# Staggering the load and the rounding of the expert weights in an attention and mixture-of-experts kernel

### What is the reference?

```python
x = x + attention(layernorm(x), W)          # scores kept from the diagonal upward; zero scores masked
x = x + experts(layernorm(x), macro_w, micro_w, gate_w, up_w, down_w)

# attention: q, k, v = split(xn @ W); softmax(masked(q @ k.T / sqrt(128))) @ v
# experts:
macro = sigmoid(xf @ macro_w)                # 4 groups, the best one is taken
micro = sigmoid(einsum('td,gde->tge', xf, micro_w))   # 2 experts in a group, both taken
w = ...                                      # normalised products of the scores, per token and expert
h = silu(einsum('td,edf->tef', xf, gate_w)) * einsum('td,edf->tef', xf, up_w)
out = einsum('te,tef,efd->td', w, h, down_w)
```

### What was edited?

SyncE issued three batches of x, the whole of the expert weights (12 transfers, 3 MB) and three small transfers of padding rows, and only then batch three of x. Now it issues the three batches and the weights of group zero alone, and then, behind each further batch of x and its second copy for the residual, one more group. The padding rows go out behind batch seven. The rounding on VectorE, which took groups zero and one in step zero and the others in steps one and two, and the remainders on GpSimd, in steps zero to three, both move to steps one to four, one group in each.

```diff
--- before.py
+++ after.py
@@ -320,28 +320,29 @@
                 sp.dma_start(xres[n.buf][:, :, :], x_v[bass.ds(n.number, 1), :, :, :].rearrange("b p i d -> (b p) i d")
                              if not isinstance(n.trip, int) else x_v[n.off]).then_inc(res_in[n.buf], 16)
 
-            load_x(Turn(R1, 0, 0))
-            load_x(Turn(R1, 0, 1))
-            load_res(Turn(R1, 0, 0))
-            load_x(Turn(R1, 0, 2))
-            for g in range(G):
+            def load_experts(g):
                 for v, src in enumerate((gate_d, up_d)):
                     sp.dma_start(wgu[:, g, v * EF:(v + 1) * EF].rearrange("p (e f) -> p e f", f=F),
                                  src[g * EPG:(g + 1) * EPG].rearrange("e p f -> p e f")).then_inc(e_in[g], 16)
                 sp.dma_start(wd[:, g, :, :], down_d[g * EPG:(g + 1) * EPG].rearrange(
                     "e (c p) d -> p (e c) d", p=P)).then_inc(e_in[g], 16)
-            sp.wait_ge(numbered, 1)
-            for g in range(G - 1):
-                sp.dma_start(scratch[G * REGION + g * P:G * REGION + (g + 1) * P, :], padrow[:, :]).then_inc(pad_out, 16)
-            load_x(Turn(R1, 0, 3))
-            load_res(Turn(R1, 0, 1))
-            load_x(Turn(R1, 0, 4))
-            load_res(Turn(R1, 0, 2))
-            load_x(Turn(R1, 0, 5))
-            for n in range(3, B):
+
+            for n in range(R1):
+                load_x(Turn(R1, 0, n))
+            load_res(Turn(R1, 0, 0))
+            load_experts(0)
+            for n in range(R1, B):
+                load_x(Turn(R1, 0, n))
+                load_res(Turn(R1, 0, n - R1 + 1))
+                if n - R1 + 1 < G:
+                    load_experts(n - R1 + 1)
+                if n == R1 + G:
+                    sp.wait_ge(numbered, 1)
+                    for g in range(G - 1):
+                        sp.dma_start(scratch[G * REGION + g * P:G * REGION + (g + 1) * P, :],
+                                     padrow[:, :]).then_inc(pad_out, 16)
+            for n in range(B - R1 + 1, B):
                 load_res(Turn(R1, 0, n))
-                if n + R1 < B:
-                    load_x(Turn(R1, 0, n + R1))
 
 
             def load_rows(s):
@@ -459,8 +460,8 @@
                     deviations2(k - 3)
                 if live(k, -2):
                     deviations1(k + 2)
-                if isinstance(k.trip, int) and k.off in range(G):
-                    lower_weights(k.off)
+                if 1 <= k.off <= G:
+                    lower_weights(k.off - 1)
                 if live(k, 1):
                     residual(k - 1)
                 if isinstance(k.trip, int) and k.off == 1:
@@ -903,11 +904,8 @@
                 if live(k, 2):
                     new_x(k - 2, 0)
                     new_x(k - 2, 1)
-                if isinstance(k.trip, int) and k.off == 0:
-                    upper_weights(0)
-                    upper_weights(1)
-                if isinstance(k.trip, int) and k.off in (1, 2):
-                    upper_weights(k.off + 1)
+                if 1 <= k.off <= G:
+                    upper_weights(k.off - 1)
                 if live(k, 0):
                     find_zeros(k, 0)
                 if live(k, 3):
```

### What did one profiled run look like?

How to read it: one execution, slowest core, us unless ns; L and a number is a source line. 1 busy time by engine, 2 the same in 40 slices (tenths; PEclk the granted TensorE clock), 3 DMA queues, 4 the chain that set the end, 5 groups by cost and what they waited for, 6 DMA issues and landing times. The chain is left out here.

```text
span 397.2 us, 9138 instructions
## 1 busy us (share of the span) xinstructions
PE 364.2 (92%) x2315; PEld 295.2 (74%) x2315; DVE 256.0 (64%) x1262; ACT 225.3 (57%) x577; POOL 244.7 (62%) x301
## 2 busy tenths in 40 slices
PE   4669999999999999985999999999989999999990
PEld 4436777777777776764688888989878888888880
DVE  3186999999999988996266654545445454545430
ACT  3357878888888887653464545454544545454530
POOL 4068758888888887775745855555535555555531
PEclk9969999999999999998599999999999999999996
DMA  8912112322222111021112211212121111111100
GB/s 220 319 31 74 56 44 86 93 85 83 83 82 85 61 60 49 27 69 44 45 34 55 71 49 48 57 41 53 54 64 54 43 50 45 45 50 51 34 29 7
DMA packets 36896, 26.13 MB, mean 66 GB/s; under 512 B 4711, under 2 KB 34792, under 8 KB 36848
## 3 DMA queue, kind: packets, MB, share of 16 engines
q1 hardware_dynamic: 31840, 16.69, 15.8%
q0 software_dynamic: 4192, 8.66, 6.2%
q10 hardware_dynamic: 816, 0.20, 0.4%
HBM read 16.40 MB, written 9.33 MB: 65 GB/s over the span
## 5 line engine op out<-in xcount | busy, mean ns | idle before, releaser
L494 POOL DMA_INDIRECT out_dram<-outb,rowin x67 | 67.9, 1013 | 80.7 <-DVE outb L1116 76.7
L1107 DVE SCALAR_TENSOR_TENSOR hid<-act_g,rowin,bank 128x256 f32<-128x256 f32 x134 | 58.4, 477 | 84.9 <-PE bank L1311 77.8
L1356 PEld LDWEIGHTS bank<-wd,hidT 128*128 128x128 f32 x536 | 70.1, 191 | 6.3 <-issue 0.8
L428 POOL DMA_INDIRECT sorted_rows<-row,place x64 | 62.9, 983 | 17.5 <-issue 17.3
L1356 PE MATMUL bank<-wd,hidT 128*128 x536 | 70.7, 275 | 0.6 <-DVE outb L1116 0.6
L1309 PE MATMUL bank<-wguh,yh 128*128 x134 | 65.6, 490 | 0.0
L626 ACT ACTIVATE yh<-bank 128x128 fp32r<-128x128 f32 x67 | 18.5, 277 | 70.4 <-PE bank L1322 70.4
L631 ACT ACTIVATE act_g<-bank 128x512 f32<-128x512 f32 x67 | 40.0, 597 | 30.5 <-PE bank L1311 30.5
L1310 PE MATMUL bank<-wgul,yh 128*128 x134 | 53.9, 402 | 0.0
L1311 PE MATMUL bank<-wguh,yl 128*128 x134 | 53.9, 402 | 0.0
L1161 PE MATMUL bank<-xnT,qT 128*128 128x512 f32 (+3 forms) x128 | 46.6, 448 | 6.6 <-DVE negmax L670 6.2
(11 more groups left out here) (155 smaller groups left out, 714.4 us busy)
## 6 DMA issues: line engine op xcount, KB each, us to landing
rowin<-sorted_rows SPq DMA_DIRECT2D x67, 68.0 KB, 1.9
xin<-in_L_attn_x_dram SPq DMA_DIRECT2D x16, 256.0 KB, 2.8
xres<-in_L_attn_x_dram SPq DMA_DIRECT2D x16, 256.0 KB, 2.7
out_dram<-outb,rowin POOLq DMA_INDIRECT x67, 2.4
wgu<-in_L_ffn_gate_w_dram SPq DMA_DIRECT2D x4, 256.0 KB, 6.2
wgu<-in_L_ffn_up_w_dram SPq DMA_DIRECT2D x4, 256.0 KB, 6.0
wd<-in_L_ffn_down_w_dram SPq DMA_DIRECT2D x4, 256.0 KB, 6.2
sorted_rows<-row,place POOLq DMA_INDIRECT x64
```

The costliest lines, as they stand in the source:

```text
L428: nc.gpsimd.indirect_dma_start(out=scratch, out_offset=bass.IndirectOffsetOnAxis(ap=place[n.buf][:, i:i + 1], axis=0), in_=row[n.buf][:, i ...
L494: nc.gpsimd.indirect_dma_start(out=out_d.rearrange("b s d -> (b s) d"), out_offset=bass.IndirectOffsetOnAxis(ap=rowin[s.buf][:, TOKEN:TOKE ...
L1107: nc.vector.scalar_tensor_tensor(out=hid[s.buf % 2][:, e * F:(e + 1) * F], in0=act_g[s.buf % 2][:, e * F:(e + 1) * F], scalar=rowin[s.buf] ...
L1356: last = nc.tensor.matmul(ps_out[:, 0:D], hidT[n.buf % 2][:, c * P:(c + 1) * P], wd[:, bass.ds(gd, 1), c, :].rearrange("p g d -> p (g d)") ...
```

### How fast was the old version?

| | us |
|---|---|
| median of 3 runs | 397.68 |
| lowest and highest run | 397.18, 399.39 |
| the profiled execution, its own time | 399.06 |
| span of its profile | 397.2 |
| busy in the span: TensorE matmul / VectorE / GpSimd / ScalarE | 364.2 / 256.0 / 244.7 / 225.3 |

### Did it help?

Run time went down by 0.7%.

| | us |
|---|---|
| before, median of 10 runs | 398.19 (396.78 to 399.39) |
| after, median of 10 runs | 395.24 (394.05 to 397.85) |
| ratio after to before | 0.993, 95% interval 0.9904 to 0.9955 |
| span of the profile, before and after | 397.2, 393.5 |

A forecast was written before the change was run, and what follows sets the result against it. A transfer, the late load of batch three of x, was taken to bound the pipeline's start. 6.0 for earlier masking, less 1.3 for casts, plus 1.0 for the clock gave 5.7 us: 392.0 us, range 389.8 to 394.8.

The forecast's parts named there:

- The wait for batch three of x: Pipeline start: batch three of x lands at about 12.8, so masking starts at about 15.2 instead of 21.22, 6.0 us less.
- The clock: TensorE's granted clock, 0.74 from 22 to 33 after its long idle: without that idle an estimated 1 us comes back.
- Two casts back in steps three and four: VectorE, steps three and four: two casts come back, costing about 1.3 us if none of it hides.
- The work is the same and the steps are full, so the gain stays to the end: Later steps: TensorE and VectorE busy nearly throughout with the same work, so the 5.7 us gain stays to the end.
- Batches four and five of x may be late behind the weights: Loads of x: each may land a little late; at worst some 3 us late, with casts paid, about 398.5 us.
- The strongest rival before the runs: VectorE in full steps: casts and instructions stretched beside the remainders take the gain back; no chance given.

### Why the prediction had the direction right and the size wrong

The forecast was 392.0 us, 5.7 us less than before: 6.0 from an earlier batch three of x, 1.0 from the clock, less 1.3 for two casts. Measured were 395.24 us against 398.19.

The main cause of the measured outcome: the change is two parts that work against each other. The new order of the loads, with one group of weights rounded (by a cast on VectorE) in each of the steps zero to three, takes about 7.2 us off (391.33 us, 0.9829 of the kernel before in the same runs). The move of the rounding and of the remainders to steps one to four gives more than half of that back: it is the difference between this 0.9829 and the 0.993 of the change, 3.9 us between the medians, and alone, with the old loads, it made the kernel slower, 400.0 us, 1.006 of before. In step four it puts on GpSimd 1.51 us of wait for the cast and a remainder of 2.37 us, ahead of the residual and the first scatter (the first transfer of batch 0's rows into the regions of their groups). From VectorE's mark (its first instruction once all scores of batch 3 are masked, for which GpSimd's residual waits) to that scatter it then took 6.36 us instead of 2.89, 3.5 us more, and with the remainder of group three left out the kernel took 391.86 us. No run has the new loads with the casts left exactly as they were (two groups in step zero), so that the 7.2 us belong to the loads and to casting one group a step together.

- **The wait for batch three of x (forecast: 6.0 us less at the first masking).** Right. VectorE's idle time there fell from 7.93 to 1.55 us, and the masking began at 15.65 instead of 21.22, 5.57 us earlier. That it did not start at 15.2 is the scores' doing: VectorE then waited for TensorE.
- **The clock (an estimated 1.0 us back).** About right, though the forecast gave no working for its figure. TensorE's idle time of 6.16 us ahead of the next scores of batch 0 fell to 0.18 us, and the granted clock stayed at 1.00 where it had been 0.74 from 22 to 33 us. VectorE's mark of batch 0 lay 7.09 us earlier than before, 1.5 us more than the masking. Both kernels run the same VectorE work between the two; before, 0.92 us of it was a wait for TensorE's scores at the low clock, and 0.36 us an instruction stretched beside a remainder in step zero, so that about 1 us belongs to the clock by subtraction; no run sets the clock apart.
- **Two casts back in steps three and four (1.3 us).** No price shows at the end, in part because one gain answers it. Step three (from batch 2's mark to batch 3's), now with a cast and three lengthened VectorE instructions in it, took 10.69 us instead of 8.82; step two, in which a cast had taken 1.67 us before, took 11.00 instead of 12.56. Both lengths are the same in the kernel of 391.33 us, so that they do not make the difference. The cast of step four was tried apart: with the remainder of group three left out but its cast still in step four, the residual began right behind the mark, the scatter 0.26 us later than it might have, and the kernel took 391.86 us.
- **The work is the same and the steps are full, so the gain stays to the end.** This is the step that failed. The prediction looked at TensorE and VectorE; it named the remainders on GpSimd only in passing, as something that might take a little back, and put no price on them. GpSimd's order in step four was: wait 1.51 us for the cast, 2.37 us of remainder, residual, and then the first scatter. Before the change step four had no remainder, and the residual started right behind its mark. So GpSimd's residual began at 53.90 although its mark was there at 50.17: 3.7 us behind it, where it had been 0.25. The first scatter came only 3.27 us earlier than before, where VectorE's mark ahead of it was 6.74 us earlier. VectorE then stood idle for 2.57 us until GpSimd's reciprocal roots came, at the end of step four, and TensorE for 2.01 us behind it. From that scatter on GpSimd runs almost without gaps, 9.82 us in the first step and 9.65 to 9.81 us in the next nine, and the shift stays between 3.25 and 3.42 us until batch 10. TensorE was as full as the prediction said, busy 86.89 of 87.37 us in those nine steps, so that nothing in them can make up a late start: the gain that is there when step four ends does stay to the end, but half of it was lost in step four.
- **Batches four and five of x may be late behind the weights.** They were not: VectorE's statistics of batch four began at 19.00 and those of batch five at 26.73, both with no wait for a transfer.

The strongest rival before the runs was that VectorE loses the gain, in casts and in instructions that run long beside a remainder. Such instructions exist: in step four three of them took 0.49, 0.61 and 0.63 us instead of about 0.16 each, one beside the remainder and two beside the residual behind it, 1.25 us more in all. But that is too little for the 3.9 us between 395.24 and 391.33, none of them stands on the way to the first scatter, which leads from VectorE's mark through the cast, the remainder and the residual, all but the cast on GpSimd, and VectorE stood idle for 2.57 us behind them in the same step. The cast alone costs next to nothing: kept in step four with its remainder left out, it left the kernel at 391.86 us. The Trainium skill, "SBUF — State Buffer", section "SBUF: two separate sides", says that VectorE, with two inputs in SBUF, and a GpSimd instruction that reads SBUF take the shared ports as an exclusive lock for a whole instruction. The trace agrees: with the rounding and remainder of group three moved to step three, behind those of group two, a VectorE instruction on 16 elements a partition, issued beside the second remainder (43.15 to 45.50), took 1.92 us and ended just when it did, at 45.5. That kernel took 396.2 us, because TensorE then waited 2.58 us and its clock fell; the rival's mechanism is real, but is not what held up this change.

What stays open is how far the wait for the cast counts by itself. With the residual put ahead of the remainder, so that no wait is left, mark to first scatter still took 5.46 us in the one trace there is, 2.6 us over the 2.89 of before, and 0.9 us under the 6.36 of the change; so the remainder itself weighs more. The times do not show it: that kernel took 394.29 us, with an interval (0.9842 to 0.993) that meets that of the change (0.9904 to 0.9955).

### What carries over to other kernels?

Before counting a gain at the start of a pipeline, follow it along each engine, also those that look half idle, to the step from which the engines run without gaps; the start of the work there is what the end sees. Here a remainder and the wait for its cast, moved into the step just ahead of that point and in front of work that was ready, took away 3.5 of the 6.7 us that had been won; with the same work one step earlier the kernel took 391.33 us instead of 395.24. A change of two parts needs a sum for each part.

### What did the runs show of the hardware?

A wait of TensorE well below that of the kernel before (6.2 us, after which the clock was 0.50 from 22 to 27 us) was already followed by the slow clock. With the rounding of group three in step three, after a wait of 2.58 us and a group of small matmuls, the granted clock was 0.50 from 50 to 55 us, and a matmul of 128x512, two passes, took 1.91 us instead of 1.02. The Trainium skill, "TensorE: Matmul & The Clock Gate", section "What's actually happening", has the clock at 1.2 or 2.4 GHz and nothing between; the 0.50 and 1.00 of these stretches agree, 0.50 being 1.2 GHz. The length of the wait does not settle it: with the residual ahead of the remainder a wait of 1.54 us at 57.1 was followed by 0.53 from 60 to 65 us, while in the changed kernel TensorE waited 2.01 us at 61.6 and the granted clock stayed at 1.00 from 60 to 70 us.

GpSimd was busy for 0.96 to 1.22 us with each scatter of 128 rows, and idle for 0.30 us between two of them, so that the four scatters of a batch took about 5 of the 9.7 us of a step (56.53 to 61.55 in the changed kernel).
